# VectorE's taps of C moved ahead of the scan, TensorE's outputs moved behind the first job of the shared bank

### What is the reference?

```
xBC = sum(conv_w[:, k] * xp[:, k:k + L, :] for k in range(4)) + conv_b   # x, B and C
dt  = softplus(A_log);  A_cum = cumsum(-dt) in each chunk
Y_diag = einsum("bclhn,bcshn,bhcls,bcshp->bclhp", C, B, Lmat, X)
states = einsum("bclhn,bhcl,bclhp->bchpn", B, decay_states, X)
S      = S * d_c + s_c                       # step of the scan over chunks
Y_off  = einsum("bclhn,bchpn,bhcl->bclhp", C, prevs, exp(A_cum))
y = (Y_diag + Y_off + D * x) * silu(z + z_bias) @ W_out.T
```

### What does the change do?

VectorE does the taps of C of the front pair ahead of the scan, carry and mask of the back pair, not behind them. TensorE does `first(v)` ahead of the outputs of the old pair, not behind them. Buffers and operations are as before.

```diff
@@ vector engine, body
                     if v == 12 and c:
                         c_stats(b - 1, 1)
-                    if has_back:
-                        scan(bb, back, gb)
-                        carry((back + 1) % NP, gb + 1)
-                        masked(gb)
                     if front == "X":
                         if a:
                             conv_first(tv, 1, W_X, XC[1 - p][:, 1, :])
                     elif front != "Z":
                         conv_first(tv, 1, front, BC[front % 2][:, 1, :])
+                    if has_back:
+                        scan(bb, back, gb)
+                        carry((back + 1) % NP, gb + 1)
+                        masked(gb)
@@ tensor engine, body
                         tokens(tb, eb, gb)
+                    first(v)
                     if has_out:
                         outputs(bo, old, go)
-                    first(v)
```

### What did one profiled run look like?

One profiled execution on the slowest core, in us unless ns is written; L12 is line 12 of the kernel. 1 busy time (PEld: TensorE's weight loads), 2 busy tenths in 40 slices (PEclk: granted clock), 3 DMA queues, 4 the chain that ended last, 5 costly groups with the idle time before them and its releaser, 6 DMA issues.

```text
span 1935.4 us, 83266 instructions
## 1 busy us (share of the span) xinstructions
PE 1687.5 (87%) x36194; PEld 1340.3 (69%) x36194; DVE 1438.1 (74%) x2623; ACT 1334.3 (69%) x2398; POOL 1217.2 (63%) x1208
## 2 busy tenths in 40 slices
PE   3888989999898999989899998989999898999872
PEld 2666767777676777767677776767777676777751
DVE  4776778786777878778787877878787787878662
ACT  5765777676767767677776767777676777767540
POOL 2454666757666675866667576666758666665643
PEclk8898999999999999999999999999999999999985
DMA  6000202121020211202021120202012020212101
GB/s 155 22 22 14 81 17 80 27 60 47 22 78 22 80 26 49 58 22 77 22 81 27 46 60 20 79 22 81 26 47 61 21 78 22 70 27 64 28 21 59
DMA packets 174052, 92.98 MB, mean 48 GB/s; under 512 B 78585, under 2 KB 169466, under 8 KB 173690
## 3 DMA queue, kind: packets, MB, share of 16 engines
q1 hardware_dynamic: 172420, 87.28, 16.3%
q10 hardware_dynamic: 1270, 0.38, 0.1%
HBM read 51.43 MB, written 36.18 MB: 45 GB/s over the span
## 4 chain that ended last, share of the span: by engine, by line
PE 36%; DVE 23%; ACT 19%; POOL 8%; issue 8%; DMA 4%; SPq 2%; ACTq 0%; DVEq 0%; POOLq 0%
PE ps L1398 19%; DVE TAP L507 5%; DVE BC L504 5%; ACT TAP L1095 5%; ACT BC L1087 4%; DVE MM L526 4%; PE ps L1381 4%; POOL BC L817 3%; PE ps L1452 3%; DMA yo_d<-YSB 3%; ACT LM L1105 3%; PE ps L1430 2%; PE ps L1518 2%; PE ps L1441 2%; PE ps L1468 2%
## 5 line engine op out<-in xcount | busy, mean ns | idle before, releaser
L817 POOL TENSOR_TENSOR BC<-BC,TAP 128x512 f32<-128x512 f32 x512 | 663.5, 1296 | 532.6 <-DVE TAP L507 528.1
L1398 PE MATMUL ps<-UT,WALL 128*128 128x260 f16 x6912 | 868.0, 275 | 90.9 <-DVE TAP L507 88.5
L1398 PEld LDWEIGHTS ps<-UT,WALL 128*128 128x128 f16 x6912 | 641.2, 98 | 230.3 <-DVE TAP L507 115.2
L1087 ACT ACTIVATE BC<-ps,PAR 128x512 f32<-128x512 f32 x512 | 397.9, 777 | 416.0 <-PE ps L1398 414.5
L504 DVE SCALAR_TENSOR_TENSOR BC<-ps,PAR,BC 128x512 f32<-128x512 f32 x512 | 381.6, 745 | 113.3 <-ACT TAP L1095 110.7
L507 DVE SCALAR_TENSOR_TENSOR TAP<-ps,PAR,TAP 128x512 f32<-128x512 f32 x544 | 403.5, 742 | 0.0
L1095 ACT ACTIVATE TAP<-ps,PAR 128x512 f32<-128x512 f32 x544 | 369.7, 680 | 0.2 <-POOL BC L817 0.2
L515 DVE TENSOR_TENSOR_SCAN SCR<-D,ps 128x144 f32<-128x144 f32 x256 | 115.8, 452 | 188.6 <-PE ps L1430 187.4
L526 DVE TENSOR_TENSOR MM<-ps,LM 128x512 f32<-128x512 f32 x256 | 176.6, 690 | 83.6 <-ACT LM L1105 83.5
L1452 PEld LDWEIGHTS ps<-BC 64*64 64x64 f32 x8192 | 144.7, 135 | 82.1 <-POOL BC L817 58.1
L1452 PE MATMUL ps<-BC 64*64 64x64 f32 x8192 | 179.3, 225 | 24.6 <-ACT YSB L1111 14.3
(11 more groups left out here) (152 smaller groups left out, 1932.9 us busy)
## 6 DMA issues: line engine op xcount, KB each, us to landing
yo_d<-YSB SPq DMA_DIRECT2D x256, 64.0 KB
LNU<-in_L_attn_u SPq DMA_DIRECT2D x16, 512.0 KB, 6.7
yd_d<-YSB SPq DMA_DIRECT2D x256, 32.0 KB
EU<-ecs_d SPq DMA_DIRECT2D x32, 256.0 KB
YDO<-yo_d SPq DMA_DIRECT2D x128, 64.0 KB
YDO<-yd_d SPq DMA_DIRECT2D x32, 256.0 KB
EU<-in_L_attn_u SPq DMA_DIRECT2D x16, 512.0 KB
out<-XRB SPq DMA_DIRECT2D x32, 256.0 KB, 2.2
```

The lines of the kernel that those rows point to most:

```text
L817: g_.tensor_tensor(dst, dst, TAP[tile][:, :], ALU.add).then_inc(f_pool.sem, 1)
L1087: a_.activation(halves(dst), tap(src, 3), ACT.Identity, bias=par[:, 4:5], scale=par[:, 3:4]).then_inc(f_act.sem, 1)
L1398: i = mm(dst, w[:, k, wp, :], utp[:, k, up, cols], start=n == 0, stop=n == KT * len(PARTS) - 1, skip_group_check=quadrant)
```

### What were the times without the change?

| | |
|---|---|
| median of 3 runs | 1936.96 us (1933.9 to 1942.21) |
| the profiled execution | 1937.22 us, span 1935.4 us |
| granted TensorE clock, mean | 0.972 |
| TensorE matmul busy | 1687.5 us (87%) |
| VectorE busy | 1438.1 us (74%) |
| ScalarE busy | 1334.3 us (69%) |
| GpSimd busy | 1217.2 us (63%) |

### Did it help?

Slower: a run takes 3.5% more time than it did.

The changed kernel took 2004.95 us (median of 4 runs, 2002.33 to 2013.46), the kernel before in the same comparison 1938.28 us: ratio 1.0347, 95% interval 1.0316 to 1.0378, so 67 us slower. The forecast was 1974 us with a range to 2000.

The account below looks back on a forecast made before the run. TensorE, busy 87% of the span, was taken as the nearest limit. Exposed waits of about 3.5 us a block, less 0.6 and some 0.5, net 2.4, times 16 add about 38 us: 1974 us, range 1948 to 2000.

Parts of the forecast that it names:

- main mechanism: VectorE's set ends with the mask, so TensorE's outputs stand exposed ahead of the C projection; about 3.5 us a block.
- VectorE's set: Between two C projections, taps first: taps 1.40, scan and carry 0.73, mask 0.69 us, ending about 1005.12 against 1005.25.
- the first job in front of the outputs: On TensorE, a long first job (1 to 2 us) hides the 0.5 us; otherwise most of it shows, some eight slots.
- what can go first: On VectorE, C taps are handed over at 1002.30 and the scan released at 1002.24, so either can go first.
- size for a plain slot: Outputs start near 1005.17, so the C projection starts near 1005.82 and not at 1005.31: plus 0.5 us.
- sum of a block: About 3.5 us of exposed slots, less 0.6 and some 0.5 us that come back: net 2.4 us per block.
- idle time ahead of the scores: On TensorE, some 0.5 us a block of short waits come back, as the C sum on GpSimd comes earlier.
- slot of x: 0.6 us a block come back where outputs now wait for the mask and a long projection can fill the gap.
- times 16: The net 2.4 us per block was multiplied by 16: about 38 us, giving 1974 us in all.
- rival of the prediction: First jobs cover new mask waits; about half of TensorE's 90.9 us of projection waits goes: 1890 us; faster given 0.09.

### Why was the prediction right in direction and too low?

**The direction and the main mechanism held.** The prediction said that VectorE's set of work between two C projections would end with the mask and not with the taps of C, and that TensorE's outputs, which need the mask and stand ahead of the C projection, would then be exposed. TensorE's idle time ahead of the outputs went from 15.0 to 127.0 us, and the way was the forecast one: 67 us slower. With VectorE's reordering alone it was 223.1 us and the kernel took 2080.5 us; with TensorE's reordering alone the kernel took 1933.9 us, 0.2% faster than before. So VectorE's order is the cause, and the first job in front of the outputs hides part of it, as the prediction had it.

**The main cause, stated outright.** With the taps of C first, VectorE starts its set only when ScalarE's taps arrive, 2.99 us after the C projection started. Then follow 2.64 us of taps, scan, carry and mask, and 0.74 us up to the end of the outputs: a closed chain of 6.37 us, which seven slots of a block show to the hundredth of a us. Before, these slots took 5.67 to 6.41 us. With scan and carry alone put back in front of the taps the kernel took 1952.0 us: the set then starts with the scan after 2.60 us, a plain slot takes 5.97 us and an undisturbed block 112.7 us, against 113.2 before and 115.9 with the change. That places 53 of the 67 us on the scan and carry behind the taps. The mask behind the taps costs nothing in an undisturbed block: the outputs are exposed (84.3 us of idle time ahead of them over that run, 15.0 before), but idle time ahead of the projections (54.8 us, before 90.9) and ahead of the scores (2.8 us, before 24.6) falls away in return. That kernel is still 13.6 us slower than the one before; this lies in six blocks (690.7 us against 677.6) in which TensorE stopped for its instructions for 13.9 us (below).

**The step on what can go first was wrong.** The prediction held that taps and scan are released at the same moment (1002.30 and 1002.24 us), so that the order costs nothing in itself. That was one slot of the kernel before, in which TensorE had idled 0.23 us ahead of the scores and so released the scan late:

```profile
999.35 1.50 PE L1398 MATMUL ps<-UT,WALL 128*128 128x260 f16 x12 [0.21 <-DVE TAP L507]
...
1001.08 0.69 PE L1452 MATMUL ps<-BC 64*64 64x64 f32 x32 [0.23 <-POOL BC L817]
```

The scan started 2.89 us after the C projection there. In slots of the same kernel without such a wait it started 2.58 to 2.65 us after it and ScalarE's taps were ready after 2.95 to 2.96 us, so that putting the scan behind them throws 0.3 to 0.4 us away. The size for a plain slot, 0.5 us, still came out near. In the slot read it was 0.41 us (5.96 to 6.37 from one C projection to the next), since VectorE's set took 2.64 us where the sum had put it at 2.82. Of the seven slots that now take 6.37 us, five had grown by 0.37 to 0.70 us, one by 0.11, and one had shrunk by 0.04.

**The sum of a block was nearly right.** The prediction put it at 3.5 us of exposed waits less 1.1 us of returns, 2.4 us. In undisturbed blocks the stretches between pairs that grew did so by 3.6 us together and those that shrank by 1.0; the blocks lost 2.7 us. That the balance fits is in part luck, since single terms were off: the idle time ahead of the scores fell by 22.7 us, 1.4 us a block, where 0.5 had been put, and VectorE's set was put 0.18 us too long. Over the slot of x, where 0.6 us were to come back, the stretch fell from 11.80 to 11.00 us, and it did so with TensorE's reordering alone too.

**The step that failed by most is "times 16".** It took every block for an undisturbed one and TensorE's work for a constant. 16 times 2.7 us is 43 us; the other 24 us are of another kind. In the blocks ten to fourteen alone 16 us came on top: there TensorE stopped for its instructions for 9.5 us, and its busy time rose by 7.0 us (522.1 against 515.0), since its clock fell to the lower level five times, three times behind such a stop and twice behind the wait for the mask ahead of the z projection. In the kernel before it stayed at full speed from 187 to 1825 us. The rest, some 9 us, is spread: 5 us ahead of the first block and in the first three, 3 us in the fifteenth; no run takes it apart.

That the stops are waits for instructions is shown by their place. In the changed kernel and three variants of it (VectorE's part alone; the mask alone behind the taps; the split projection, with the outputs between the halves of the C projection) there are 58 stops. All end 1.2 to 1.6 us after the end of a 16 KB packet of TensorE's queue of instructions, all stand at the same one of every 256 instructions (two are off by one), and 256 is what a packet holds (73,680 instructions, 288 packets). The kernel before has none in its steady part. The Trainium skill, page "Runtime: NRT & Kernel Launch", section "Instruction fetch mechanics", says that instructions come in blocks of 16 KiB, the next fetched while the current one runs, and that the cost of crossing is mostly hidden. The trace agrees on the size (288 packets, 4.72 MB) and, for the kernel before, on the hiding; for the changed one it does not. What is late is the packet's start: 3.5 to 5.7 us after TensorE passed the border before it, ahead of the eight stops of the blocks ten to fourteen; over the run the median is 0.9 us. In the steady part of the kernel before the latest start was 3.3 us after it, and TensorE passed one border only 1.3 us after the packet's end, no more than where it goes on after a stop, so that kernel had little in reserve. In the 5 us ahead of six of the eight stops other transfers kept the DMA engines 54 to 89% busy (16% in the mean), ahead of two only 9%; the same bursts stand in the kernel before without a stop. Why the packets start late, mostly from the eighth to tenth block on, in each kernel with a changed order on VectorE and hardly with TensorE's alone (0.8 us), stays open: each kernel was profiled once, no run was made on it, and the link between VectorE's order and these stops is seen, not explained.

**The rival of the prediction did not come.** It had half of TensorE's 90.9 us of idle time ahead of the projections vanish at no price, 1890 us. 36.7 us of it did vanish, and 22.7 us ahead of the scores; the price was 112.0 us ahead of the outputs.

**What was expected of the experiments and missed.** For scan and carry put back, the range 1970 to 2000 us was too high: the mask at the end of the set was held to be what costs, and it cost nothing in an undisturbed block. That the set would start 0.2 to 0.4 us earlier had been foreseen, and 0.4 came. For the outputs between the halves of the C projection 1910 to 1935 us were expected and 1999.7 measured: four plain slots did fall from 6.37 to 5.70 to 5.79 us, but over the slot of z 2.2 us were lost, 1.5 of them since a projection ran at the lower clock in most blocks, and the stops for instructions grew from 12.4 to 23.8 us.

### What carries over to other kernels?

When two pieces of work are exchanged on one engine, follow the closed chain from one use of the shared buffer to the next, and sum it from slots in which nothing waited; the piece that is released first should stay first, even by 0.4 us. What the next engine needs may stand last if the set starts early enough: with the mask last and the scan first an undisturbed block took 112.7 us, with the mask last and the taps first 115.9. In an in-order queue a job that waits blocks the ready one behind it. Multiply a gain or loss by the number of blocks only with a margin: here 43 us came from the chain, and stops for instructions and the lower clock added 16 us in five of the sixteen blocks.

### What did the runs show of the hardware?

TensorE can wait for its own instructions in an unrolled program: stops of 0.3 to 3.3 us, mostly within a group of matmuls, each at the border of two packets of 256 instructions (16 KB), with the packet ending 1.2 to 1.6 us before TensorE went on. They made 12.4 us in the changed kernel, 14.4 us with scan and carry in front of the taps, 16.0 us with VectorE's part of the change alone, 23.8 us with the split projection, and nothing in the steady part of the kernel before.

The same idle time can leave the clock at full speed or take it down, and one kernel shows both. With VectorE's part of the change, TensorE waits for the mask ahead of the z projection once a block, 1.56 us in nearly all. In the changed kernel the projection behind that wait ran at the lower clock in 3 of 14 blocks, with the split projection in 10 of 14, with VectorE's part alone in none of 14. Two blocks of the changed kernel, 1.48 and 2.74 us for the same twelve matmuls:

```profile
741.88 0.43 PE L1468 MATMUL ps<-BC,SCR 128*16 128x64 f32 x16 [1.57 <-DVE MM L526]
...
742.47 1.48 PE L1398 MATMUL ps<-UT,WALL 128*128 128x256 f16 x12
...
1682.27 0.43 PE L1468 MATMUL ps<-BC,SCR 128*16 128x64 f32 x16 [1.56 <-DVE MM L526]
...
1682.91 2.74 PE L1398 MATMUL ps<-UT,WALL 128*128 128x256 f16 x12
```

With the split projection TensorE had idled 0.97 to 1.20 us shortly before that wait in each of these blocks, in the changed kernel mostly 0.31. But there, too, the clock stayed up in four blocks, so what decides in a given block no run shows. In the kernel before, a wait of 1.51 us in each block left it at full speed (1.50 us for twelve). The Trainium skill, page "TensorE: Matmul & The Clock Gate", Part 1, says that the clock has the two levels of 1.2 and 2.4 GHz and is set by how busy the engine has been recently; the durations of 1.50 and 2.74 us agree with two levels, and the counts of 0, 3 and 10 of 14 show that no single wait settles it.
